# Row maxima of the first two batches from fp32 products in 32-row tiles, in an attention and expert kernel

## What was changed

Batches 0 and 1 get their row maxima from fp32 scores: a second, permuted weight `wd` projects them again so that each head has its own 32-row tile (two groups of four heads), VectorE masks these rows, and TensorE multiplies 16 rows of a tile by themselves into one of four banks. The stacks are still built for all batches, for the scores of the exponential; GpSimd now splits batch 0 too. ScalarE makes the second part of batches 0 to 2 by a cast, and its six DMAs of batch 2 now stand before the two activations that make `mask2`, those of batch 1 behind them. GpSimd fills the constant rows of stacks 3 and 4 first, and fills `v_sb` between the parts of batch 1. The warming matmuls of steps 0 and 1 and the 24 ahead of step 0 are left out.

```diff
-            return bank[{0: PV, 2: POST}.get(b, Q)]
+            return bank[VM if b == 1 else Q]
+        def direct_home(b, g):
+            return bank[PV][:, 0:T] if b == 0 and g == 0 else bank[POST][:, g * T:(g + 1) * T]
...
@@ gpsimd
-            g.memset(v_sb[:, :, :, :, :], 0.0).then_inc(values_made, 1)
...
+            for k in (3, 4):
+                g.memset(stack[k][ROW_MASK:P, 0, :, :].rearrange("p h t -> p (h t)").bitcast(F32), minus_pair).then_inc(last_rows_made, 1)
+            def mask_q(b):
+                pool.wait_ge(q_copied, q_count(b))
+                pool.wait_ge(cond_all_in[b % NCOND], 16 * (b // NCOND + 1))
+                if b >= 2:
+                    pool.wait_ge(part2_made, b - 1)
+                if 2 <= b < CAST + 2:
+                    pool.wait_ge(part1_cast, b - 1)
+                g.tensor_tensor(qm[:, b % 2, :], q_sb[:, b % NQ, :], cond_all[:, b % NCOND, :], ALU.mult).then_inc(qm_made, 1)
+            def make_first(b):
...
+                g.tensor_copy(parts[:, r, 0, :], qm[:, k, :]).then_inc(part0_made, 1)
+                pool.wait_ge(part0_made, b + 1)
+                g.tensor_tensor(rest[:, k, :], qm[:, k, :], parts[:, r, 0, :], ALU.subtract).then_inc(rest_made, 1)
...
-            make_parts(1)
-            make_parts(2)
+            mask_q(0)
+            make_first(0)
+            mask_q(1)
+            make_third(0)
+            make_first(1)
+            g.memset(v_sb[:, :, :, :, :], 0.0).then_inc(values_made, 1)
+            pool.wait_ge(values_made, 1)
+            g.memset(v_sb[:, :, :, :, DK:DK + 1], 1.0).then_inc(values_made, 1)
+            make_third(1)
+            mask_q(2)
+            make_first(2)
+            g.tensor_copy(ident_b[:, :], ident[:, :]).then_inc(consts_made, 1)
+            make_third(2)
...
@@ sync
+            for part in range(3):
+                stack_of(sp, 0, 0, part)
             load_x(sp, 4)
             load_cond(sp, 4)
+            for b in (2, 1):
+                for part in range(3):
+                    stack_of(sp, b, 0, part)
...
@@ tensor
+            def project_direct(b, g):
+                if b == 0:
+                    pe.wait_ge(wd_in, 16)
+                    pe.wait_ge(x_in[0], 16)
+                else:
+                    pe.wait_ge(x_in[b % NX], 16)
+                    pe.wait_ge(direct_masked, 2)
+                t_.matmul(direct_home(b, g), wd_sb[:, g, :], x_sb[:, b % NX, :], start=True, stop=True).then_inc(direct_done, 1)
+            def direct_scores(b, h):
+                n, g, j = NH * b + h, h // HB, h % HB
+                if h % HB == 0:
+                    pe.wait_ge(direct_masked, (1, 2, 3, 3)[2 * b + g])
+                if n >= HB:
+                    pe.wait_ge(max_done, n - HB + 1)
+                rows = slice(j * 2 * DK, j * 2 * DK + DK)
+                for q in range(NT):
+                    mm = t_.matmul(bank[j][:, q * T:(q + 1) * T], qd[rows, b, g, q * P:(q + 1) * P], qd[rows, b, g, :],
+                                   start=True, stop=True)
+                mm.then_inc(s1_done, 1)
...
             keep_warm(5)
+            project_direct(0, 0)
+            project_direct(0, 1)
             project_q(0)
             project_q(1)
-            project_q(2)
-            keep_warm(24)
+            project_direct(1, 0)
+            project_direct(1, 1)
...
-                    if there(s):
+                    if s < DIRECT:
+                        direct_scores(s, h)
+                    elif there(s):
                         scores_for_max(s, h)
                     if there(s - 2):
                         scores_for_exp(s - 2, h)
-                    elif s < 2:
-                        keep_warm(2)
+                    if s == 0 and h == 2:
+                        project_q(2)
...
@@ scalar
+            def cast_second(b):
+                act.wait_ge(rest_made, b + 1)
+                a.copy(parts[:, b % NPARTS, 1, :], rest[:, b % 2, :]).then_inc(part1_cast, 1)
+            act.dma_start(wd_sb[:, :, :], wdT).then_inc(wd_in, 16)
+            load_cond(act, 0)
             act.dma_start(wq_sb[:, :], wqT).then_inc(wq_in, 16)
...
+            copy_q(0)
             copy_q(1)
-            copy_q(0)
-            stack_first(act, 1)
+            cast_second(0)
             copy_q(2)
+            stack_of(act, 0, 1, 0)
+            cast_second(1)
+            stack_of(act, 0, 1, 1)
+            stack_of(act, 0, 1, 2)
+            cast_second(2)
+            for part in range(3):
+                stack_of(act, 2, 1, part)
             act.wait_ge(cond_in, 16)
...
             a.activation(mask2[:, 0, :, :], all_heads, ACT.Copy, bias=NEG, scale=-NEG).then_inc(mask_made, 1)
             a.copy(mask2[:, 1, :, :], all_heads).then_inc(mask_made, 1)
-            need_parts(act, 1)
-            for slot in range(6):
-                stack_part(act, 1, 1, slot)
+            for part in range(3):
+                stack_of(act, 1, 1, part)
...
-                    if h < 2 and s >= 1 and there(s + 1):
+                    if h < 2 and s >= 2 and there(s + 1):
...
-                    if h >= 4 and there(s + 2):
+                    if h >= 4 and s >= 1 and there(s + 2):
...
@@ vector
+            for k in range(3):
                 minus_rows(k)
+            def mask_direct(b, g, n):
...
+                    v.tensor_tensor(qd[:, b, :, :], bank[POST][:, :].rearrange("p (g t) -> p g t", g=2), c, ALU.mult).then_inc(direct_masked, 1)
...
+                    v.tensor_tensor(qd[:, b, g, :], direct_home(b, g), cond_all[:, b % NCOND, :], ALU.mult).then_inc(direct_masked, 1)
+            mask_direct(0, 0, 1)
+            mask_direct(0, 1, 1)
...
                     if there(s):
                         reduce_max(s, h)
+                    if h == 5 and s == 0:
+                        mask_direct(1, 0, 2)
...
@@ host
+    heads = np.asarray(L0_cond_Wq).reshape(2, HB, dk, -1)
+    wdT = np.stack([heads.transpose(3, 1, 0, 2), heads[::-1].transpose(3, 1, 0, 2)], axis=1).reshape(-1, 2, NH * dk)
```

More of the change, by code:

```diff
@@ L40, with adaln_ffn @@
 NCOND = 4
-def adaln_ffn(nc, x, cond, wqT, woT, routerT, guT, dnT, out):
+DIRECT = 2
+HB = 4
+CAST = 3
+def adaln_ffn(nc, x, cond, wqT, wdT, woT, routerT, guT, dnT, out):
     B, D, T = x.shape
@@ L99, in adaln_ffn @@
         wq_sb = sb("wq_sb", [P, P])
+        wd_sb = sb("wd_sb", [P, 2, P])
+        qd = sb("qd", [P, DIRECT, 2, T])
         wo_sb = sb("wo_sb", [P, P])
@@ L184, in adaln_ffn @@
         wq_in = sem("wq_in")
+        wd_in = sem("wd_in")
+        direct_done = sem("direct_done")
+        direct_masked = sem("direct_masked")
         wo_in = sem("wo_in")
@@ L195, in adaln_ffn @@
         rest_made = sem("rest_made")
[L196 to L200, removed]
+        part1_cast = sem("part1_cast")
+        part1_made = sem("part1_made")
+        part2_made = sem("part2_made")
+        last_rows_made = sem("last_rows_made")
         stack_in = sems("stack_in", NSTACK)
@@ L310, in make_parts, with make_second, make_third @@
                 g.tensor_copy(parts[:, r, 0, :], qm[:, k, :]).then_inc(part0_made, 1)
-                pool.wait_ge(part0_made, b)
+                pool.wait_ge(part0_made, b + 1)
                 g.tensor_tensor(rest[:, k, :], qm[:, k, :], parts[:, r, 0, :], ALU.subtract).then_inc(rest_made, 1)
[L313 to L316, removed]
+            def make_second(b):
+                g.tensor_tensor(parts[:, b % NPARTS, 1, :], qm[:, b % 2, :], parts[:, b % NPARTS, 0, :],
+                                ALU.subtract).then_inc(part1_made, 1)
+            def make_third(b):
+                pool.wait_ge(rest_made, b + 1)
+                if b < CAST:
+                    pool.wait_ge(part1_cast, b + 1)
+                else:
+                    pool.wait_ge(part1_made, b - CAST + 1)
+                g.tensor_tensor(parts[:, b % NPARTS, 2, :], rest[:, b % 2, :], parts[:, b % NPARTS, 1, :],
+                                ALU.subtract).then_inc(part2_made, 1)
+            def make_parts(b):
+                mask_q(b)
+                make_first(b)
+                make_second(b)
+                make_third(b)
             def split_max(b):
@@ L427, in load_cond @@
         def load_cond(eng, b):
[L428 to L431, removed]
+            if b >= NCOND:
+                eng.wait_ge(qm_made, b - NCOND + 1)
+            if NCOND <= b < NCOND + DIRECT:
+                eng.wait_ge(direct_masked, 2 if b == NCOND else 3)
             eng.dma_start(cond_all[:, b % NCOND, :], cond[b:b + 1, :].to_broadcast([P, T])).then_inc(cond_all_in[b % NCOND], 16)
@@ L440, in need_parts, with stack_of @@
         def need_parts(eng, b):
[L441 to L444, removed]
+            eng.wait_ge(part2_made, b + 1)
             if b >= NSTACK:
                 eng.wait_ge(s2_done, NH * (b - NSTACK + 1))
-        def stack_first(eng, side):
-            eng.wait_ge(first_hi, 1)
+        def stack_of(eng, b, side, part):
```

(32 more changed lines are left out.)

40 lines of the change are left out of this document (15 added, 25 removed).

## The computation

```python
q = xt @ Wq.T
qh = q.reshape(B, T, NH, dk).transpose(0, 2, 1, 3)      # B 16, T 256, NH 8, dk 16
scores = scale * jnp.einsum('bhqd,bhkd->bhqk', qh, qh)
logits = (scores * cmask + (1.0 - cmask) * NEG) * rmask
attn = jax.nn.softmax(logits, axis=-1)
ctx = jnp.einsum('bhqk,bhkd->bhqd', attn, qh)
out = ctx.transpose(0, 2, 1, 3).reshape(B, T, D) @ Wo.T
...
expert = top_idx[:, 0]; weight = top_w[:, 0]            # softmax of the two best router logits
act = jax.nn.silu(gate) * up
out = jnp.einsum('eth,te->th', jnp.einsum('eti,ehi->eth', act, down_w), combine)
return x + out
```

## Baseline

| what | us |
|---|---|
| median of 3 runs (lowest, highest) | 225.25 (224.76, 228.97) |
| profiled execution, span | 222.5 |
| TensorE busy | 209.4 (94%) |
| VectorE, ScalarE, GpSimd busy | 146.2, 133.9, 113.9 |
| first row maximum of batch 0 on VectorE starts | 12.79 |
| row maxima of batch 0, turned, copied by VectorE | 20.57 |
| first scores for the exponential (step 2) on TensorE | about 25.0 |
| on GpSimd: mask multiply, cast, subtraction of 128x256 | 0.72, 0.40, 0.67 each |
| on GpSimd: filling `v_sb` (two instructions) | 1.37 + 0.18 |
| one row-maximum reduction on VectorE (128x512) | 0.68 |

### Its profile

The page is one execution under the profiler, slowest core; times in us unless marked ns, Lnnn a source line. Parts: engine busy times, 40 slices in busy tenths (PEclk is TensorE's granted clock), DMA queues, the critical chain, the costliest instruction groups (busy, mean ns, idle before and its releaser), DMA issues.

```text
span 222.5 us, 5401 instructions
## 1 busy us (share of the span) xinstructions
PE 209.4 (94%) x1723; PEld 149.9 (67%) x1723; DVE 146.2 (66%) x403; ACT 133.9 (60%) x298; POOL 113.9 (51%) x212
## 2 busy tenths in 40 slices
PE   7999899999999999999999998988999999999970
PEld 5998757767757766766776764547577777777750
DVE  2878887889889889879887984664753233323330
ACT  2361378888888878788888887853534343434310
POOL 5664775367347437525511101305527777777752
PEclk9999999999999999999999999999999999999997
DMA  5686576789795799677696450003807645543210
GB/s 173 176 193 141 149 186 151 225 236 206 169 246 163 195 271 244 156 220 191 181 236 175 113 158 26 26 29 87 229 24 193 193 143 153 152 141 104 83 44 0
DMA packets 44987, 34.39 MB, mean 155 GB/s; under 512 B 6220, under 2 KB 42975, under 8 KB 44960
## 3 DMA queue, kind: packets, MB, share of 16 engines
q1 hardware_dynamic: 26896, 18.77, 31.5%
q0 software_dynamic: 2944, 8.24, 12.8%
q10 hardware_dynamic: 15120, 7.04, 12.7%
HBM read 16.91 MB, written 7.28 MB: 109 GB/s over the span
## 4 chain that ended last, share of the span: by engine, by line
PE 84%; POOL 5%; issue 3%; DVE 2%; DMA 2%; ACT 2%; POOLq 1%; ACTq 0%
PE bank L596 14%; PE bank L572 13%; PE bank L718 12%; PE bank L584 12%; PE bank L737 4%; PE bank L739 4%; PE bank L554 4%; PE bank L617 4%; PE bank L539 4%; PE bank L625 3%; PE bank L606 3%; PE bank L709 2%; PE bank L729 2%; DMA got<-rows_dram,take_i 2%; PE bank L547 1%
## 5 line engine op out<-in xcount | busy, mean ns | idle before, releaser
L930 DVE TENSOR_REDUCE row_max<-bank 128x2 f32<-128x512 f32 x128 | 84.6, 684 | 9.5 <-PE bank L572 9.4
L799 ACT ACTIVATE probs<-bank 128x512 f32<-128x512 f32 x128 | 75.6, 598 | 19.2 <-PE bank L584 15.3
L572 PE MATMUL bank<-stack 96*128 96x256 bf16 x256 | 49.3, 273 | 0.8 <-DMA stack<-parts 0.3
L584 PE MATMUL bank<-stack 99*128 99x256 bf16 x256 | 48.4, 272 | 0.4 <-ACT probs L799 0.2
L596 PE MATMUL bank<-probs,v_sb 128*32 128x256 f32 x512 | 34.3, 385 | 0.2 <-ACT probs L799 0.2
L572 PEld LDWEIGHTS bank<-stack 96*128 96x128 bf16 x256 | 21.1, 97 | 14.9 <-DVE row_max L930 5.2
L718 PE MATMUL bank<-gu_sb,gotT 128*128 x92 | 31.1, 461 | 0.0
L305 POOL TENSOR_TENSOR qm<-q_sb,cond_all 128x256 f32<-128x256 f32 x15 | 11.0, 730 | 38.0 <-ACT q_sb L784 38.0
L584 PEld LDWEIGHTS bank<-stack 99*128 99x128 bf16 x256 | 23.9, 97 | 6.8 <-ACT probs L799 3.4
L554 PE MATMUL bank<-ident 128*128 128x128 f32 x148 | 21.8, 291 | 1.9 <-POOL ident L289 1.6
L596 PEld LDWEIGHTS bank<-probs,v_sb 128*32 128x32 f32 x512 | 13.4, 109 | 12.7 <-ACT probs L799 4.9
(11 more groups left out here) (160 smaller groups left out, 316.9 us busy)
## 6 DMA issues: line engine op xcount, KB each, us to landing
stack<-parts SPq DMA_DIRECT2D x96, 64.0 KB, 3.1
stack<-parts ACTq DMA_DIRECT2D x96, 64.0 KB, 3.1
gu_sb<-in_guT SPq DMA_DIRECT2D x8, 352.0 KB, 4.3
rows_dram<-h_sb SPq DMA_DIRECT2D x16, 132.5 KB, 2.4
x_sb<-in_x SPq DMA_DIRECT2D x16, 128.0 KB, 3.9
rows_dram<-in_x SPq DMA_DIRECT2D x4, 512.0 KB, 4.9
cond_all<-in_cond SPq DMA_DIRECT2D x12, 128.0 KB, 4.4
dn_sb<-in_dnT SPq DMA_DIRECT2D x4, 256.0 KB, 3.5
```

What stands on the lines that cost most here:

```text
L572: mm = t_.matmul(bank[h % 2][:, q * T:(q + 1) * T], stack[k][0:ROWS, 0, h, q * P:(q + 1) * P], stack[k][0:ROWS, 1, h, :], start=True, stop ...
L584: mm = t_.matmul(bank[2 + h % 2][:, q * T:(q + 1) * T], stack[k][0:ROWS2, 0, h, q * P:(q + 1) * P], stack[k][0:ROWS2, 1, h, :], start=True ...
L799: a.activation(probs[:, h, :, :].rearrange("p k t -> p (k t)"), bank[2 + h % 2][:, 0:NT * T], ACT.Exp, scale=float(DK) ** -0.5).then_inc(e ...
L930: v.tensor_reduce(row_max[:, b % 2, h, :], bank[h % 2][:, 0:NT * T].rearrange("p (q k) -> p q k", q=NT), AX.X, ALU.max).then_inc(max_done, 1)
```

## Forecast, written ahead of the run

Steps 0 and 1 were taken as bound by a chain through all engines: projection, ScalarE copy, GpSimd splitting, `split_max`. 225.25 + 8 (delay) + about 0.5 (slower clock) gave 233.7 us, range 229.6 to 237.5.

## On the chip

Slower: a run takes 5.7% more time than it did.

The changed kernel takes 238.45 us (median of 4 runs, 237.85 to 239.38) against 225.34 us: the ratio is 1.0566, with a 95% interval of 1.0518 to 1.0614. It is slower by 13.1 us. The forecast was slower, 233.7 us, with a range up to 237.5.

What follows compares the result with a forecast made beforehand.

Steps and rivals of the forecast that it cites:

- The wait: Steps 0 and 1: ScalarE's order delays projection 3's copy to 24.6 us, batch 0's turn to about 28.5; everything later moves 8 us.
- 6.4 us from this turn to the next, and about 0.5 for a slower clock: Batch 0's turn to the next: no less than the earlier 6.4 us; slower TensorE clock adds about 0.5 us to the total.
- It stands idle before that, and without warming matmuls it probably runs slower: TensorE before batch 0's turn at about 28.5 us: idle, then probably slower for a while, about 0.5 us.
- Afterwards TensorE gives nothing back: From step 2 on: TensorE is 94% busy, so the 8 us delay is not recovered.
- The way to the other side: Projection 3's copy not held up, batch 1 reduced by 20.6 rather than 25 us: 220.9 us; chance of faster 0.05.

## Review

### Why the prediction was right in direction and too low

The main cause of the 13.1 us is a wait that the change puts into the program order of ScalarE and GpSimd; a low TensorE clock under fp32 products is the second. "Turn" below is TensorE's turning of one batch's row maxima, without which the next step cannot pass its second head. In the profiles the first turn moved by 8.3 us (20.21 to 28.52), the second by 13.0 (26.74 to 39.73) and the third by 14.7 (33.79 to 48.53): 8.3 us of wait, 4.7 us between the first two turns and 1.7 us between the second and the third.

**The wait: right.** The prediction followed the copy of projection 3 behind the third cast on ScalarE, six DMA issues and the two activations that make the mask rows, and then GpSimd's parts and the splitting of the maxima; it put the first turn at 28.5 us, and it came at 28.52. The steps on the way were near as well: the third cast began at 16.21 for a forecast of 16.0, and the copy was done at 24.58 for 24.6. That the order is the cause is shown twice: with only the copies of projection 3 and of batch 0's values moved up, both turns came 7.1 us earlier and the kernel took 233.41 us; and with the new order kept but the fp32 products taken out and all warming matmuls put back it still took 236.44 us, 4.75% over the kernel before.

The last tenth was luck. The first copy came at 7.34 us, not 7.1, and GpSimd's work up to the third cast took 8.4 us, not 8.9. And a step was left out: six more DMA issues, of batch 1's stack, also stand between the activations and the copy. They ran beside the activations, 20.33 to 24.17 us, and ended 0.2 us after them. So the copy waited for the issues in the end. Moving the activations alone would hardly have helped: twelve issues in a row, 4.01 and 3.84 us, would by an estimate from these two times have ended at about 24.1 us.

**"6.4 us from this turn to the next, and about 0.5 for a slower clock": the step that failed.** It was right that the clock would fall, and the size was wrong: the turns were 11.2 us apart instead of 6.5, and 1.7 us more were lost before the third turn, with the clock at half until about 44 us. Together that is 6.4 us in the profiles where the sum allowed 0.5. The term was taken as if the work between the turns were the same as before. It is not: step 1 now has fp32 products, two in a row per head, 1.1 us for a lone head at full clock and 2.07 at half, with a projection and a turn of values between them that take away the overlap of the heads, and VectorE's reductions wait for them. Neither the low clock nor the fp32 products does this alone. The kernel before without warming matmuls, with a granted clock of 0.50 over the first half of the stage, had its turns 6.9 us apart and lost 0.7%. With the early copies, the fp32 products and 14 warming matmuls up to the turn, at a granted clock of 1.00 up to 26 us, they were 7.8 us apart. With fp32 products for batch 0 alone and a clock of 0.50 at the turn, back at 1.00 from about 27 us, they were 6.8 us apart. Only both together gave 11.2.

**"It stands idle before that, and without warming matmuls it probably runs slower": half of the reason.** Idleness does take the clock down: the kernel before without warming matmuls was granted 0.50 after 5.41 us without work, with no fp32 score product in it. But here the clock was down at about 13 us, ahead of the long wait, in a stretch in which TensorE was 4.45 of 5.00 us busy, and after the turn it did not come back. That is the products of few rows: with two warming matmuls after each head TensorE was busy without a gap and granted 0.50; with the products widened to 32 rows it was granted 0.50; with the same number of products over all 128 rows, the order of the engines the same, it was granted 1.00 beyond 26 us. So putting the warming matmuls back would not have saved the change: between the heads they took the overlap of the tiles away as well, and the kernel took 263.19 us.

**"Afterwards TensorE gives nothing back": held.** From the third turn to the fourteenth the two profiled executions stay 14.4 to 14.9 us apart, and their spans differ by 14.6. The medians differ by 13.1; the profiled execution of the changed kernel, at 238.89 us, was above its median.

**The way to the other side**, 220.9 us with the copy not held up, did not exist in any version tried. With the copy of projection 3 early and batch 0's maxima split first, the first turn came at 18.62 us, ahead of the kernel before, and the kernel still took 230.74 us, with the turns 11.4 us apart. Two things held the second turn near 30 us, and each would have done so alone: the clock at 0.50, and GpSimd, which had the maxima split at 29.92 us because it first made batch 4's parts from a projection that ScalarE copied at 24.80. With products over 128 rows and the clock at 1.00 the second turn still came at 29.77, behind that same chain. The gain that the change could bring was small from the start: batch 0's reductions began at 9.70 instead of 12.79 us, and were done at 17.2 instead of 18.8 us.

**What stays open.** The low clock was worth 3.4 us in its stage, 11.2 against 7.8; for the whole kernel the ratios 1.0286 and 1.0213 of that pair overlap. Among the kernels with fp32 products of few rows the clock fell between about 13 and 17 us (worked out from the granted clock of the windows from 11 to 21 us), and what sets the moment was not found. Six DMA issues of ScalarE took from 4.0 to 5.5 us in kernels that differ little there, for a reason not found. No version moved the copy of projection 4 ahead of the issues and activations as well, so it is not shown what the early maxima are worth once ScalarE's order is fully mended, nor whether a version with batch 0 alone direct and wide products would beat the kernel before.

### What to carry to other kernels

When a change adds a cast, a DMA or a wait to an engine's prologue, walk that engine's program from the new instruction to the next one that another engine waits for: here one cast that waits for GpSimd had six DMA issues, 3.8 us of activations with six more issues beside them, and then the copy behind it that everything needed; moving that copy gave back 7.1 us at the next two turns and 5.0 us of the kernel. Then walk on to the next batch: the copy of the following projection was still held up in the same way, and it set the next turn in four of the versions. When the kind of matmul changes, do not take a stage's length from the rows of the old kind: price the new kind at both clocks, alone and overlapped, since a lone head took 2.07 us at half clock where the old pair took 0.61. An engine that waits elsewhere gains nothing from work that is ready sooner.

### What the runs showed of the hardware

- fp32 products over 16 or 32 rows let the granted TensorE clock fall to 0.50 (the 1.2 GHz level) while the engine was busy for 5.00 of 5.00 us; in the version with 128 rows instead of 32, as many products kept it at 1.00 (2.4 GHz) from 16 to 26 us, with the engine busy for 5.00 and 4.65 of 5.00 us. Each stretch is from one profiled execution; the mean clocks of all executions agree (0.975 to 0.982 against 0.950 to 0.957).
- Products in different 32-row tiles overlap: three heads in 1.15 us at full clock. With a 128-row matmul between them each takes 1.12 us by itself, and 2.07 at half clock. The Trainium skill, TensorE: Matmul & The Clock Gate, says under "Why this matters for your kernels" that small products placed in distinct row groups run concurrently; the 1.15 us for three heads agrees.
- ScalarE's DMA issues take their place in its program: an activation that stands behind six of them started only at 20.27 us, after 4.01 us of issues. Issues that stand behind activations do not wait for these to end: from 20.33 to 24.17 us, six issues ran beside the two activations ahead of them.
